# Second attention's causal mask added by VectorE on the way into SBUF, in place of a mask matmul

## The diff under test

The mask becomes a 128x128 fp32 tile, the mask matmul is gone, and the score matmul starts the bank itself. Before the row maximum of the second attention, DVE adds the mask to the bank's four heads and writes the sum to one of two SBUF tiles, `masked`. Row maximum and exponentials read that tile. The next score matmul waits for the addition (`masked_done`), the addition for the exponentials of two groups before. The identity in bf16 is gone, and with it one count of the constants' semaphore.

```diff
-        ident_bf = sb("ident_bf", [P, P], BF16)
-        causal = sb("causal", [P, HG, P], BF16)
+        causal = sb("causal", [P, P])
+        masked = [sb(f"masked{i}", [P, HG, P]) for i in range(2)]
...
             def score2(b, g):
-                free_scores(1, b * NG + g)
+                if b * NG + g:
+                    pe.wait_ge(masked_done, b * NG + g)
                 pe.wait_ge(qk_done, b + 1)
                 pe.wait_ge(k2_done, b + 1)
-                mm(b_score[1][:, :], ident_bf[:, :], causal[:, :, :], start=True, stop=False)
                 mm(b_score[1][:, :], qk2[b % 2][:, 0, :], k2[b % 2][:, g * HG:(g + 1) * HG, :],
-                   start=False, stop=True).then_inc(scores[1], 1)
+                   start=True, stop=True).then_inc(scores[1], 1)
...
                 for h in range(HG):
                     head = g * HG + h
-                    last = a_(prob[t][b % 2][:, head, :], b_score[t][:, h * P:(h + 1) * P], ACT.Exp,
+                    shown = masked[m % 2][:, h, :] if t else b_score[0][:, h * P:(h + 1) * P]
+                    last = a_(prob[t][b % 2][:, head, :], shown, ACT.Exp,
                               bias=negmax[t][b % 2][:, head:head + 1], accum_out=rowsum[t][b % 2][:, head:head + 1])
...
             def rowmax(t, b, g):
-                dve.wait_ge(scores[t], NG * b + g + 1)
-                v.tensor_reduce(negmax[t][b % 2][:, g * HG:(g + 1) * HG],
-                                b_score[t][:, :].rearrange("p (h k) -> p h k", h=HG), AX.X, ALU.max,
+                m = NG * b + g
+                dve.wait_ge(scores[t], m + 1)
+                shown = b_score[t][:, :].rearrange("p (h k) -> p h k", h=HG)
+                if t:
+                    if m >= 2:
+                        dve.wait_ge(exp_done[1], m - 1)
+                    if m == 0:
+                        dve.wait_ge(const_done, 4 + NE)
+                    v.tensor_tensor(masked[m % 2][:, :, :], shown, causal[:, :].unsqueeze(1).broadcast_to([P, HG, P]),
+                                    ALU.add).then_inc(masked_done, 1)
+                    dve.wait_ge(masked_done, m + 1)
+                    shown = masked[m % 2][:, :, :]
+                v.tensor_reduce(negmax[t][b % 2][:, g * HG:(g + 1) * HG], shown, AX.X, ALU.max,
                                 negate=True).then_inc(negmax_done[t], 1)
```

More of the change, by code:

```diff
@@ L178, in build_program @@
             for name in ("scores", "negmax_done", "exp_done", "rinv_done", "norm_done", "pT_psum", "pT_done", "pv_done"))
+        masked_done = sem("masked_done")
         oT_done, wo_done, x2_done = sem("oT_done"), sem("wo_done"), sem("x2_done")
@@ L341, in _ @@
             pool.wait_ge(id_done, 1)
-            g.tensor_copy(ident_bf[:, :], ident[:, :]).then_inc(const_done, 1)
             g.memset(ones[:, :], 1.0).then_inc(const_done, 1)
             g.memset(minus_half[:, :], -0.5).then_inc(const_done, 1)
-            link(g.memset(causal[:, :, :], 0.0))
-            g.affine_select(out=causal[:, :, :], in_=causal[:, :, :], compare_op=ALU.is_ge, fill=NEG, base=0,
-                            pattern=[[0, HG], [-1, P]], channel_multiplier=1).then_inc(const_done, 1)
+            link(g.memset(causal[:, :], 0.0))
+            g.affine_select(out=causal[:, :], in_=causal[:, :], compare_op=ALU.is_ge, fill=NEG, base=0,
+                            pattern=[[-1, P]], channel_multiplier=1).then_inc(const_done, 1)
             link(g.memset(headmask[:, :], float(DH2) ** -0.5))
@@ L475, in gate_out @@
                 pe.wait_ge(gate_q, grp + 1)
-                pe.wait_ge(const_done, 5 + NE)
+                pe.wait_ge(const_done, 4 + NE)
                 mm(gate_bank[grp][:, GB:GB + GB * 4], ones[:, :], gq[:, :, :], start=True, stop=True).then_inc(gate_mm, 1)
@@ L1159, in _ @@
                 if a is not None:
-                    dve.wait_ge(const_done, 5 + NE)
+                    dve.wait_ge(const_done, 4 + NE)
                     dve.wait_ge(qk_done, a + 1)
```

## The computation

```python
def attention(x, c_attn_w, c_proj_w):          # H = 16 heads, hd = 8
    b, t, c = x.shape
    hd = c // H
    q, k, v = jnp.split(x @ c_attn_w, 3, axis=-1)
    ...
    att = jnp.einsum('bhqd,bhkd->bhqk', q, k) / jnp.sqrt(jnp.asarray(hd, x.dtype))
    causal = jnp.tril(jnp.ones((t, t), bool))
    att = jnp.where(causal, att, jnp.asarray(-jnp.inf, att.dtype))
    att = jax.nn.softmax(att, axis=-1)
    y = jnp.einsum('bhqk,bhkd->bhqd', att, v)
    y = y.transpose(0, 2, 1, 3).reshape(b, t, c)
    return y @ c_proj_w
...
x = x + _L0_attn_ref(_L0_cond_ref(x, ...), Wq, Wk, Wv, Wo, bo)      # first attention: no mask
x = x + _L0_ffn_ref(_L0_cond2_ref(x, ...), ...)                     # attention above, then experts
```

## Where the time went without the edit

| | |
|---|---|
| time, median of 3 runs | 384.44 us (382.83 to 385.25) |
| the profiled execution | 382.76 us, span 380.9 us |
| PE busy | 344.3 us, 90% |
| DVE busy | 211.4 us, 55% |
| ACT busy | 191.4 us, 50% |
| POOL (GpSimd) busy | 95.7 us, 25% |
| granted TensorE clock, mean | 0.998 |
| chain that ended last | PE 68%, DVE 15%, issue 8%, ACT 6% |

### Its profile

One profiled execution on the slowest core, in us unless ns is written; L12 is line 12 of the kernel. 1 busy time (PEld: TensorE's weight loads), 2 busy tenths in 40 slices (PEclk: granted clock), 3 DMA queues, 4 the chain that ended last, 5 costly groups with the idle time before them and its releaser, 6 DMA issues.

```text
span 380.9 us, 6794 instructions
## 1 busy us (share of the span) xinstructions
PE 344.3 (90%) x2244; PEld 239.9 (63%) x2244; DVE 211.4 (55%) x576; ACT 191.4 (50%) x689; POOL 95.7 (25%) x131
## 2 busy tenths in 40 slices
PE   3999899999999699899999999997978888889995
PEld 2457857566977567577766776665564555456774
DVE  2612253543264967768758758676657674246323
ACT  1231023344644637577487396584547576636331
POOL 7000200012130413615344335153331332301000
PEclk9999999999999999999999999999999999999999
DMA  4995731500051000100001001000000000000000
GB/s 126 317 309 167 219 115 48 153 2 0 2 172 50 8 20 0 27 1 12 15 0 28 0 2 25 3 9 18 2 1 2 0 1 2 0 3 29 0 0 29
DMA packets 24006, 18.22 MB, mean 48 GB/s; under 512 B 3236, under 2 KB 20516, under 8 KB 23844
## 3 DMA queue, kind: packets, MB, share of 16 engines
q1 hardware_dynamic: 23540, 17.71, 15.5%
q10 hardware_dynamic: 432, 0.08, 0.1%
HBM read 17.25 MB, written 0.52 MB: 47 GB/s over the span
## 4 chain that ended last, share of the span: by engine, by line
PE 68%; DVE 15%; issue 8%; ACT 6%; DMA 1%; POOL 1%; SPq 0%; DVEq 0%; ACTq 0%
PE bank L657 7%; PE bank L508 6%; PE bank L524 6%; PE bank L645 6%; PE bank L446 5%; PE bank L594 5%; PE bank L534 5%; PE bank L558 4%; PE bank L428 4%; PE bank L458 4%; PE bank L432 4%; DVE negmax L988 2%; PE bank L549 2%; ACT prob L799 2%; PE bank L511 2%
## 5 line engine op out<-in xcount | busy, mean ns | idle before, releaser
L988 DVE TENSOR_REDUCE negmax<-bank 128x4 f32<-128x512 f32 x64 | 44.1, 689 | 44.9 <-PE bank L594 26.3
L370 POOL TENSOR_TENSOR prob<-prob,rinv 128x512 f32<-128x512 f32 x32 | 33.3, 1042 | 101.6 <-DVE rinv L994 101.5
L799 ACT ACTIVATE prob<-bank,negmax 128x128 f32<-128x128 f32 x128 | 45.2, 368 | 26.7 <-DVE negmax L988 26.5
L808 ACT ACTIVATE probT<-bank 128x512 f32<-128x512 f32 x64 | 38.0, 598 | 12.5 <-PE bank L534 12.3
L524 PE MATMUL bank<-k,q 128*128 128x256 f32 x128 | 33.6, 385 | 2.6 <-ACT prob L799 2.6
L657 PEld LDWEIGHTS bank<-hid_all,xTw 128*128 128x128 f32 x256 | 30.5, 192 | 5.1 <-issue 4.7
L1063 DVE SCALAR_TENSOR_TENSOR sT<-bank,wtok,sT 128x128 f32<-128x128 f32 x64 | 18.0, 344 | 27.6 <-PE bank L657 27.6
L594 PE MATMUL bank<-ew,qk 128*128 128x512 f32 x64 | 32.7, 592 | 0.0
L924 DVE TENSOR_SCALAR hid_all<-bank 128x512 f32<-128x512 f32 x20 | 13.7, 691 | 33.2 <-PE bank L428 16.8
L657 PE MATMUL bank<-hid_all,xTw 128*128 128x128 f32 x256 | 31.5, 277 | 0.0
L645 PE MATMUL bank<-sT,hid_all 128*128 128x512 f32 x64 | 30.9, 599 | 0.6 <-ACT xTw L827 0.6
(11 more groups left out here) (147 smaller groups left out, 648.5 us busy)
## 6 DMA issues: line engine op xcount, KB each, us to landing
ew<-in_L_cond_expert_wi SPq DMA_DIRECT2D x8, 512.0 KB, 4.0
ew<-in_L_cond_expert_wo SPq DMA_DIRECT2D x8, 512.0 KB, 5.4
hid_all<-in_L_ffn_w SPq DMA_DIRECT2D x1, 1024.0 KB, 4.7
sw<-in_L_cond_share_wi SPq DMA_DIRECT2D x3, 256.0 KB, 4.6
sw<-in_L_cond_share_wo SPq DMA_DIRECT2D x3, 256.0 KB, 5.4
x_all<-in_x SPq DMA_DIRECT2D x2, 256.0 KB, 4.7
wq_s<-in_L_attn_Wq SPq DMA_DIRECT2D x1, 512.0 KB, 6.0
wk_s<-in_L_attn_Wk SPq DMA_DIRECT2D x1, 512.0 KB, 6.8
```

The source lines that it names most:

```text
L370: g.tensor_tensor(part, part, rinv[t][b % 2][:, heads].unsqueeze(2).broadcast_to([P, HG, P]), ALU.mult).then_inc(norm_done[t], 1)
L799: last = a_(prob[t][b % 2][:, head, :], b_score[t][:, h * P:(h + 1) * P], ACT.Exp, bias=negmax[t][b % 2][:, head:head + 1], accum_out=rows ...
L808: a_(probT[t][m % 2][:, :, :], b_probT[t][:, :], ACT.Copy).then_inc(pT_done[t], 1)
L988: v.tensor_reduce(negmax[t][b % 2][:, g * HG:(g + 1) * HG], b_score[t][:, :].rearrange("p (h k) -> p h k", h=HG), AX.X, ALU.max, negate=Tr ...
```

## A guess before measuring

TensorE was taken to bound most of the kernel (68% of the chain), DVE and ACT the steps' ends and last steps. Gains of 6 and 3 us against 8 us lost gave about -1 us: 383.5 us, range 377.5 to 390.0 us.

## Measured

Run time went up by 2.7%.

The kernel after took 394.41 us, median of four runs (393.3 to 396.45), against 384.85 us for the kernel before in the same comparison: ratio 1.027, 95% interval 1.0234 to 1.0307. It is 9.6 us slower; 383.5 us had been forecast, with 390.0 us as the upper end of the range.

The account below looks back on a forecast made before the run.

Parts of the forecast that it names:

- The mask matmul was worth about 3 us on the chain: Between the serial places, some fifteen mask matmuls of 0.21 us were to leave TensorE's chain, a gain of 3 us.
- An addition costs 0.69 us, plus 0.05 us of semaphore: Each of 32 DVE additions over 128x512 was put at the row maximum's 0.69 us, plus some 0.05 us of semaphore.
- the price of the exponentials from SBUF: Exponentials reading SBUF: their price was not in the rows and was taken as unchanged.
- Six serial places: Where exponentials (1.25 us) and mask matmul (0.39 us) precede the next score matmul, an addition replaces them: 1.0 us each, 6 us gained.
- The additions cost 8 us in all: DVE's in-order queue stops TensorE: 1.0 us in each of five full steps, 1.5 us in each of two after.
- one copy of oT behind one addition: At 203.6 us DVE's copy of oT precedes the values matmul; 0.75 us more on DVE was to stop TensorE there.
- The forecast's strongest way to be slower: Every full step pays both delays (1.5 us) and the freed bank brings little because in-order ACT sets the pace: 389.5 us.
- Slower by over 1%: Whole kernel: outcome slower by over 1%, chance 0.26, beside 0.43 within 1% and 0.31 faster by over 1%.

## Afterwards

### Why the prediction was wrong

**The main cause.** The change puts 32 additions of 0.69 us into DVE's in-order queue. DVE was only 55% busy over the span, but in the second half of every full step its queue had almost no gap left, and TensorE waits there for what stands behind the additions. A kernel that has the mask matmul left out and an unrelated instruction of 0.68 us behind each of those 32 row maxima, off the path of the scores, took 395.8 us, against 379.2 us without that instruction. A full step, at full clock, grew from 25.5 to 27.4 us by it, exactly the length that it has in the kernel after. Outside the full steps TensorE's lowered clock, which comes with this waiting, is part of the 16.6 us.

**The sum, in measured terms.** The mask matmul away: -4.1 us. DVE's time: +16.6 us. The addition put ahead of the maximum and the exponentials reading SBUF: +7.9 us (403.7 against 395.8 us, both with the bank freed by the exponentials). The bank freed by the addition: -9.3 us (403.7 to 394.4 us). Each term is the difference to the next kernel of one row, so that they lead from 383.3 to 394.4 us is no check on them, and the clock is in the last three. (The kernel before took 383.3 us beside three of these kernels and 383.5 us beside the one with the instruction added.) In the profiled executions of the four kernels after the first term (mask matmul left out, instruction added on DVE, addition in its place, bank freed early) the span was 378.8, 394.0, 403.7 and 392.1 us, and TensorE was busy 339.5, 345.0, 352.3 and 344.5 us with the same matmuls. So of the last two differences in span, 9.7 and -11.6 us, up to 7.3 and 7.8 us are matmuls that the lower clock drew out.

An estimate with the clock set apart goes by the lengths of the steps. With filler matmuls that kept the clock up, the seven steps from 137 us on, in which the second attention takes scores, were 12.0 us longer together than with the mask matmul merely left out; the eighth, at 312 us, is 0.7 us shorter in the kernel after than there, at full clock in both; the lowered clock adds about 3.5 us; the mask matmul takes off 4.1 us. That is about 10.7 us slower, where 9.6 to 11.1 us were measured.

**The mask matmul was worth about 3 us on the chain.** Right, a little small: 4.1 us.

**An addition costs 0.69 us, plus 0.05 us of semaphore.** Right on the addition: 0.690 us. The prediction took the price of the exponentials from SBUF as unchanged; the same exponentials took 392 ns after against 370 ns before.

**Six serial places gain 1.0 us each by the early freeing, 6 us.** This step failed, and first by a misread row. The forecast had TensorE standing 4.5 us at six places before the mask matmul for one group of exponentials, and some 3 us at five more. Those rows sum the waits of weight loads and of matmuls, so that one place counts twice. The mask matmul by itself, its weight load left out, waited in the kernel before (releaser, us, times):

```profile
  ACT sw L799: 1.9, 3
  ACT ew L799: 1.2, 2
```

TensorE stood 3.1 us for exponentials at five places, 0.6 us each, and the early freeing could spare it no more of such standing; in the kernel after 0.6 us in all are left before the score matmul, for an addition. What it spared came back elsewhere: the matmuls stood 2.5 us before and 8.4 us after for DVE's copy of oT. Against the kernel before only the step at 312 us became shorter, by 1.2 us; the steps that begin at 137, 263 and 289 us, which hold such places too (at 154.6, 270.1 and 299.6 us), became longer by 1.8, 2.9 and 1.3 us. Undoing the early freeing costs 9.3 us, for with the addition in the loop the wait for the exponentials grows: to 7.1 us of standing before the score matmul, and a lower clock behind it. So the early freeing mostly avoids a cost that the addition brings, and is little gain over the kernel before.

**The additions cost 8 us in all, 1.0 us in each of five full steps and 1.5 us in each of the two after.** The mechanism was right, and this term was mis-sized most: the instruction on DVE alone cost 16.6 us with its effect on the clock, and the estimate above has 12.0 us without. A full step lost 1.9 us. The forecast looked at one copy of oT behind one addition, and at the last addition of the step. With that copy moved ahead of the addition the full steps became only 0.2 us shorter, since TensorE then stood 0.90 and 1.22 us for copies of probT on ACT, which had its row maxima late. The stages are all at work in three steps only, not five, but the two at their sides behaved alike (1.8 and 1.7 us longer than before the change). In a full step four additions cost about three quarters of their length.

**TensorE's clock was left out.** In the kernel after TensorE ran at the lower of its two levels, 1.2 in place of 2.4 GHz, for some microseconds after stretches in which it had waited for DVE in several places: eight fp32 products of the output projection took 3.61 and 2.57 us in two steps, against 2.02 us at the full clock. With filler matmuls in those waits they took 2.02 us again, the mean clock rose from 0.985 to 0.996, and four steps were 3.5 us shorter together; one later step fell to the lower clock instead, and the total came to 392.8 us, 1.7 us less, which is within the uncertainty. So the clock is a part of the loss, about 3.5 us by the steps. With the mask matmul missing and no addition it stayed at 0.998 or more, so that the missing matmuls did not lower it; in every kernel with the longer DVE queue it fell somewhere, but not in the same steps. The Trainium skill, page "TensorE: Matmul & The Clock Gate", section "What's actually happening", has the two levels and that idleness leads to the lower. The trace agrees on the levels: a matmul of the output projection took 275 ns in the median and 551 ns at most. On idleness it is less plain, since TensorE had no gap over 1.41 us in the 10 us ahead of the first fall.

**The forecast's strongest way to be slower**, every full step with both delays at 1.5 us and a bank that brings little, 389.5 us, had the direction right and was 5 us short. Slower by over 1% had been given a chance of 0.26.

What stays open: how the 7.9 us divide between the clock, the longer way from scores to exponentials and the exponentials' own price. At 128 exponentials and 33 ns the last cannot be more than 4.2 us, and in full steps all three are nothing. Nor was it tried to keep the clock up in every step at once, or found out what decides in which step it falls.

### What to carry to other kernels

Work moved from the busiest engine to one that is "only" half busy costs most of its length wherever that engine's queue is, for a stretch, what everybody waits for; here three quarters, part of it by way of TensorE's clock. Read the receiving engine's busy share and its idle gaps in the stretch where the work will stand, follow all that stands behind it in the queue up to the next true gap, and not just the next instruction. An earlier release of a buffer pays only in stretches where that release, and no queue behind it, ends last. And when a row tells how long an engine stood and how often, look whether it sums two kinds of instructions, as weight loads and matmuls here, before multiplying by the number of places.

### What the runs showed of the hardware

- Row maxima over 128x512 fp32 took 683 ns from PSUM and 686 ns from SBUF (medians of 32 each in the kernel after). The Trainium skill, page "Perfetto Trace Analysis", section "Optimizing Scalar/DVE Operations", gives DVE about twice the overhead on PSUM (125 against 60 ns); the trace does not show it for this instruction, and the measurement decides.
- Exponentials of 128x128 took 33 ns longer from SBUF than others took from PSUM in the kernel after (392 against 359 ns), and 22 ns longer than the same exponentials from PSUM in the kernel before (370 ns). The same section puts ScalarE at 93 against 51 ns, 42 ns apart; the trace agrees in direction, with a smaller difference.
- TensorE's clock fell although the engine was far from idle: in the kernel after it was busy 7.11 of the 10 us from 150 us on, with no single gap over 1.41 us, and the next 10 us ran at a mean of 0.83. The busy time does not explain it: with the bank freed late TensorE was busy only 6.94 us of the same stretch, with the second row maximum 6.97 us and gaps up to 1.69 us, and in both the next 10 us ran at 1.00. In the kernel after itself it was busy 6.27 us from 260 us on, and the clock stayed at 1.00.
